# Gated cross-attention: the gated product and the residual sum kept in the context bank until the norm

### Which function is being tuned?

```python
# x: (32, 112, 512), memory: (32, 375, 256), all float32
memory_proj = einsum('bme,de->bmd', memory, W_mem)
scores = einsum('bnd,bmd->bnm', x, memory_proj) / sqrt(512)
attn = softmax(scores, axis=-1)
context = einsum('bnm,bmd->bnd', attn, memory_proj)
gate = sigmoid(einsum('bnf,df->bnd', concatenate([x, context], -1), W_gate) + b_gate)
fused = x + gate * context
out = fused * rsqrt(mean(square(fused), -1) + 1e-6) * norm_w
```

### What does the change do?

The gated product u and the residual sum h are written over the context columns in their PSUM bank instead of into SBUF, and the square and the norm read them there. So the next context products wait for the norm (`y_ready`) instead of for the gated product (`u_ready`). Inside a group the norm goes ahead of the bias add, and the square ahead of the split of the memory. At the end of a group the second q piece goes ahead of the gate products and the first scores ahead of the third q piece, with ScalarE and VectorE reordered to match. The end of the last group keeps its SBUF buffers (`late_u`, `late_h`).

```diff
-        z, h, y = work[:, 0:2], work[:, 2:4], work[:, 4:6]
-        u, squares = work[:, 6], work[:, 7]
+        z, late_h, y = work[:, 0:2], work[:, 2:4], work[:, 4:6]
+        late_u, squares = work[:, 6], work[:, 7]
...
-            def context(g, t, part=WHOLE, cols=ALL, bank=ctx_ps):
+            def context(g, t, part=WHOLE, cols=ALL, bank=ctx_ps, late=False):
                 pe.wait_ge(wmT_lo_ready, EC)
                 if t > 0 and part[0] == 0:
-                    pe.wait_ge(u_ready, TILES * g + t)
+                    pe.wait_ge(u_ready if late else y_ready, TILES * g + t)
...
                 else:
                     q_piece(g + 1, 0, 0)
+                    q_piece(g + 1, 0, 1)
                     gate_am(g, TILES - 1)
                     context(g, TILES - 1)
-                    q_piece(g + 1, 0, 1)
+                    score(g + 1, 0)
                     q_piece(g + 1, 1, 0)
-                    score(g + 1, 0)
...
-            def square(g, t, cols=ALL, i=0):
+            def square(g, t, cols=ALL, i=0, h=ctx_ps):
...
-                act.activation(squares[:, cols], h[:, t % 2, cols], ACT.Square, scale=D ** -0.5,
+                act.activation(squares[:, cols], h[:, cols], ACT.Square, scale=D ** -0.5,
...
                         exponentials(g, b)
+                    if b >= 3:
+                        square(g, b - 3)
...
                         split_mem(*after)
-                    if b >= 3:
-                        square(g, b - 3)
...
                     q_high(g + 1, 0, 0)
+                    square(g, TILES - 2)
+                    q_high(g + 1, 0, 1)
                     tanh(g, TILES - 1)
-                    q_high(g + 1, 0, 1)
+                    exponentials(g + 1, 0)
                     square(g, TILES - 1)
                     q_high(g + 1, 1, 0)
-                    exponentials(g + 1, 0)
...
-            def gate_context(g, t, cols=ALL, i=0, bank=ctx_ps):
+            def gate_context(g, t, cols=ALL, i=0, bank=ctx_ps, u=ctx_ps):
...
-            def fuse(g, t, cols=ALL, i=0):
+            def fuse(g, t, cols=ALL, i=0, u=ctx_ps, h=ctx_ps):
...
-                dve.scalar_tensor_tensor(out=h[:, t % 2, cols], in0=u[:, cols], scalar=0.5,
+                dve.scalar_tensor_tensor(out=h[:, cols], in0=u[:, cols], scalar=0.5,
...
-            def norm(g, t, cols=ALL):
+            def norm(g, t, cols=ALL, h=ctx_ps):
...
+                    if b >= 3:
+                        norm(g, b - 3)
                     if b >= 2:
                         add_bias(g, b - 2)
-                    if b >= 3:
-                        norm(g, b - 3)
...
+                else:
+                    gate_context(g, TILES - 2)
+                    amT_low(g, GROUP - 1)
+                    fuse(g, TILES - 2)
+                    q_low(g + 1, 0, 0)
                     norm(g, TILES - 2)
-                    for cols in HALVES:
-                        norm(g, TILES - 1, cols)
-                else:
-                    q_low(g + 1, 0, 0)
+                    q_low(g + 1, 0, 1)
                     add_bias(g, TILES - 1)
-                    norm(g, TILES - 2)
                     gate_context(g, TILES - 1)
-                    q_low(g + 1, 0, 1)
                     fuse(g, TILES - 1)
                     maximum(g + 1, 0)
                     q_low(g + 1, 1, 0)
```

More of the change, by code:

```diff
@@ L404, in group @@
                     for cols, bank in zip(HALVES, late_ps):
-                        context(g, TILES - 1, cols=cols, bank=bank)
+                        context(g, TILES - 1, cols=cols, bank=bank, late=True)
                 else:
                     q_piece(g + 1, 0, 0)
+                    q_piece(g + 1, 0, 1)
                     gate_am(g, TILES - 1)
                     context(g, TILES - 1)
-                    q_piece(g + 1, 0, 1)
+                    score(g + 1, 0)
                     q_piece(g + 1, 1, 0)
-                    score(g + 1, 0)
             def warm_up(products):
@@ L612, in group @@
                         split_mem(*after)
-                square(g, TILES - 2)
                 if last:
+                    square(g, TILES - 2, h=late_h[:, 1 - LAST_SLOT])
                     for i, cols in enumerate(HALVES):
@@ L617, in group @@
                     for i, cols in enumerate(HALVES):
-                        square(g, TILES - 1, cols, i)
+                        square(g, TILES - 1, cols, i, late_h[:, LAST_SLOT])
                 else:
                     q_high(g + 1, 0, 0)
+                    square(g, TILES - 2)
+                    q_high(g + 1, 0, 1)
                     tanh(g, TILES - 1)
-                    q_high(g + 1, 0, 1)
+                    exponentials(g + 1, 0)
                     square(g, TILES - 1)
                     q_high(g + 1, 1, 0)
-                    exponentials(g + 1, 0)
             group(0, False, first=True)
@@ L676, in gate_context @@
                                          op0=ALU.add, op1=ALU.mult).then_inc(u_ready, 1)
-            def fuse(g, t, cols=ALL, i=0):
+            def fuse(g, t, cols=ALL, i=0, u=ctx_ps, h=ctx_ps):
                 dve.wait_ge(x_loaded[t % X_SLOTS], 16 * x_slot_use(g, t))
                 dve.wait_ge(u_ready, TILES * g + t + 1 + i)
-                dve.scalar_tensor_tensor(out=h[:, t % 2, cols], in0=u[:, cols], scalar=0.5,
+                dve.scalar_tensor_tensor(out=h[:, cols], in0=u[:, cols], scalar=0.5,
                                          in1=x_rows[:, t % X_SLOTS, cols],
                                          op0=ALU.mult, op1=ALU.add).then_inc(h_ready, 1)
-            def norm(g, t, cols=ALL):
+            def norm(g, t, cols=ALL, h=ctx_ps):
                 dve.wait_ge(rstd_ready, TILES * g + t + 1)
                 dve.wait_ge(y_stored[t % 2], 16 * (y_slot_use(g, t) + 1))
-                dve.scalar_tensor_tensor(out=y[:, t % 2, cols], in0=h[:, t % 2, cols],
+                dve.scalar_tensor_tensor(out=y[:, t % 2, cols], in0=h[:, cols],
                                          scalar=rstd[:, t % 2:t % 2 + 1], in1=norm_w[:, cols], op0=ALU.mult, op1=ALU.mult).then_inc(y_ready, 1)
@@ L782, in group @@
                         wmT_low(0)
+                    if b >= 3:
+                        norm(g, b - 3)
                     if b >= 2:
                         add_bias(g, b - 2)
-                    if b >= 3:
-                        norm(g, b - 3)
-                amT_low(g, GROUP - 1)
-                gate_context(g, TILES - 2)
-                fuse(g, TILES - 2)
                 if last:
+                    amT_low(g, GROUP - 1)
+                    gate_context(g, TILES - 2, u=late_u)
+                    fuse(g, TILES - 2, u=late_u, h=late_h[:, 1 - LAST_SLOT])
                     for cols in HALVES:
@@ L793, in group @@
                     for i, cols in enumerate(HALVES):
-                        gate_context(g, TILES - 1, cols, i, late_ps[i])
+                        gate_context(g, TILES - 1, cols, i, late_ps[i], late_u)
                     for i, cols in enumerate(HALVES):
-                        fuse(g, TILES - 1, cols, i)
+                        fuse(g, TILES - 1, cols, i, late_u, late_h[:, LAST_SLOT])
+                    norm(g, TILES - 2, h=late_h[:, 1 - LAST_SLOT])
+                    for cols in HALVES:
+                        norm(g, TILES - 1, cols, late_h[:, LAST_SLOT])
+                else:
+                    gate_context(g, TILES - 2)
+                    amT_low(g, GROUP - 1)
+                    fuse(g, TILES - 2)
+                    q_low(g + 1, 0, 0)
                     norm(g, TILES - 2)
-                    for cols in HALVES:
-                        norm(g, TILES - 1, cols)
-                else:
-                    q_low(g + 1, 0, 0)
+                    q_low(g + 1, 0, 1)
                     add_bias(g, TILES - 1)
-                    norm(g, TILES - 2)
                     gate_context(g, TILES - 1)
-                    q_low(g + 1, 0, 1)
                     fuse(g, TILES - 1)
```

### What does the profiler show before the change?

One profiled execution on the slowest core, in us unless ns is written; L12 is line 12 of the kernel. 1 busy time (PEld: TensorE's weight loads), 2 busy tenths in 40 slices (PEclk: granted clock), 3 DMA queues, 4 the chain that ended last, 5 costly groups with the idle time before them and its releaser, 6 DMA issues.

```text
span 298.3 us, 4924 instructions
## 1 busy us (share of the span) xinstructions
PE 288.5 (97%) x1638; PEld 249.7 (84%) x1638; DVE 191.3 (64%) x327; ACT 172.4 (58%) x364; POOL 161.3 (54%) x132
## 2 busy tenths in 40 slices
PE   6999999999999999999999999999999999999992
PEld 2989888878899988878899988878889898888881
DVE  3787657877564257777674247777667335777755
ACT  4786666556547555657635555656644756555442
POOL 0001754858926544866953645584981953555302
PEclk9999999999999999999999999999999999999997
DMA  7998366646461732747562451756644332543001
GB/s 289 421 321 208 103 239 225 212 135 219 140 220 48 269 112 66 238 152 251 177 210 105 133 186 64 263 175 212 217 140 151 128 116 104 166 153 105 37 35 70
DMA packets 15426, 50.83 MB, mean 170 GB/s; under 512 B 1712, under 2 KB 1968, under 8 KB 15152
## 3 DMA queue, kind: packets, MB, share of 16 engines
q1 hardware_dynamic: 15408, 50.60, 50.5%
HBM read 43.25 MB, written 7.34 MB: 170 GB/s over the span
## 4 chain that ended last, share of the span: by engine, by line
PE 87%; DVE 5%; DMA 3%; ACT 2%; issue 1%; DVEq 0%; POOL 0%; POOLq 0%; SPq 0%
PE gate_ps L275 34%; PE ctx_ps L275 14%; PE am_bank L275 11%; PE q_ps L275 11%; PE score_ps L275 11%; PE pT_ps L315 3%; DVE work L682 2%; PE am_bank L332 2%; DMA mems_raw<-in_mems 2%; DMA xT_raw<-in_xT 1%; PE q_ps L424 1%; ACT work L513 1%; DVE top L648 1%; DVE pT_lo L636 1%; ACT pT_hi L481 0%
## 5 line engine op out<-in xcount | busy, mean ns | idle before, releaser
L820 POOL TENSOR_TENSOR memT_lo<-mems_raw,memT_hi 128x752 fp32r<-128x752 f32 x30 | 55.9, 1862 | 78.3 <-ACT memT_hi L481 78.3
L820 POOL TENSOR_TENSOR mem_lo<-mems_raw,mem_hi 128x768 fp32r<-128x768 f32 x30 | 56.3, 1877 | 3.4 <-ACT mem_hi L481 3.3
L275 PE MATMUL gate_ps<-wgx_hi,xT_hi 128*128 128x512 f32 x112 | 44.6, 398 | 0.0
L275 PE MATMUL gate_ps<-wgx_hi,xT_lo 128*128 128x512 f32 x112 | 43.9, 392 | 0.0
L275 PE MATMUL gate_ps<-wgx_lo,xT_hi 128*128 128x512 f32 x112 | 43.8, 391 | 0.0
L604 ACT ACTIVATE am<-am_bank,share 112x256 f32<-112x256 f32 x32 | 15.2, 476 | 46.3 <-PE am_bank L275 46.3
L682 DVE SCALAR_TENSOR_TENSOR work<-work,x_rows 128x512 f32<-128x512 f32 (+1 forms) x29 | 41.5, 1435 | 0.6
L636 DVE TENSOR_TENSOR pT_lo<-pT_ps,pT_hi 128x336 fp32r<-128x336 f32 x32 | 16.2, 508 | 35.7 <-ACT pT_hi L481 35.7
L690 DVE SCALAR_TENSOR_TENSOR work<-work,rstd,norm_w 128x512 f32<-128x512 f32 (+1 forms) x29 | 35.5, 1226 | 1.0 <-POOL rstd L881 1.0
L506 ACT ACTIVATE probs<-score_ps,shift 112x375 f32<-112x375 f32 x32 | 18.4, 575 | 23.6 <-DVE shift L650 23.6
L838 POOL TENSOR_TENSOR guarded<-meansq,eps 128x1 f32<-128x1 f32 x27 | 5.2, 191 | 47.3 <-ACT work L513 47.3
(11 more groups left out here) (101 smaller groups left out, 728.7 us busy)
## 6 DMA issues: line engine op xcount, KB each, us to landing
mems_raw<-in_mems SPq DMA_DIRECT2D x32, 760.0 KB, 4.5
x_rows<-in_x SPq DMA_DIRECT2D x28, 256.0 KB, 4.8
out<-work SPq DMA_DIRECT2D x27, 256.0 KB, 5.1
xT_raw<-in_xT SPq DMA_DIRECT2D x8, 640.0 KB, 5.7
xT_raw<-in_xT SPq DMA_DIRECT2D x4, 512.0 KB, 5.0
work<-in_wgT SPq DMA_DIRECT2D x1, 1024.0 KB, 6.3
x_rows<-in_wgT SPq DMA_DIRECT2D x1, 1024.0 KB, 10.8
wm_raw<-in_wm SPq DMA_DIRECT2D x1, 512.0 KB, 3.6
```

Source lines behind the costliest of these rows:

```text
L275: mm = pe.matmul(out, left, right, start=first and i == 0, stop=last and i == n - 1)
L820: return pool.tensor_tensor(out, in_, high.bitcast(F32), ALU.subtract)
```

### How fast was the old version?

| | |
|---|---|
| time, median of three runs | 299.85 us |
| the profiled execution: time, span of the core | 300.09 us, 298.3 us |
| TensorE (PE) busy | 288.5 us, 97% |
| VectorE (DVE) busy | 191.3 us, 64% |
| ScalarE (ACT) busy | 172.4 us, 58% |
| GpSimd (POOL) busy | 161.3 us, 54% |
| chain of work that ended last | PE 87%, DVE 5%, DMA 3%, ACT 2% |
| residual sum (L682), 29 passes | 41.5 us, mean 1435 ns |
| norm (L690), 29 passes | 35.5 us, mean 1226 ns |
| gated product (L675), 28 passes | 19.0 us, mean 677 ns |
| square (L513), 29 passes | 17.8 us, mean 615 ns |

### What happened to the run time?

New time over old: 0.9967, so close to no change.

The changed kernel took 300.61 us and the kernel before 301.49 us (medians of 21 runs each, 298.89 to 301.79 and 299.72 to 303.16); the ratio is 0.9967, with a 95% interval of 0.9952 to 0.9982. So the change makes the kernel faster by about 1.0 us.

What follows compares the result with a forecast made beforehand. The prediction took TensorE to bound the kernel, busy 288.5 of 298.3 us. Its terms, -0.5 to -0.8 and +0 to +0.9 us, summed to about -0.3 us, giving 299.5 us, range 298.8 to 300.8.

Steps and rivals of the forecast that it cites:

- The mechanism: In the groups, a shorter residual sum lets the square, pT_hi and pT_lo go earlier, winning perhaps 0.5 us on TensorE.
- first term: Attention products inside the groups wait less for pT_lo: -0.5 to -0.8 us.
- the most that can be won is about 0.8 us: Inside the groups, TensorE's only listed wait, attention products for pT_lo in three places, was taken as the ceiling: 0.8 us.
- The wait at the ends of the groups: At three group ends the last context products wait for the norm: a stall of 0 to 0.3 us.
- Inside the groups: Norm right behind pT_lo ends near 131.7, before the context weights load at 132.04: fits with 0.3 us to spare.
- The shorter passes: On VectorE, residual sum (1435 ns) and norm (1226 ns) come near 677 ns, with almost none of that on the path.
- The sum: Over the whole kernel, -0.5 to -0.8 us and +0 to +0.9 us give about -0.3 us.
- The strongest way to slower: Norm late by 0.5 us at three group ends and 0.05 us in some 15 steady stages: about 302 us.

### Why was the prediction wrong?

The prediction called no change the likeliest (-0.3 us, 299.5 us, 0.67 for within 0.3%); the kernel became faster by a ratio of 0.9967 (0.9952 to 0.9982), about 1.0 us. The mechanism was named rightly, and the size of its first term was not. That 300.61 us lies inside the forecast's range of 298.8 to 300.8 us says little: the range was set beside 299.85 us for the kernel before, which took 301.49 us when the two were timed together; 0.9967 of 299.85 us is 298.9 us, at the lower edge of the range.

- **The main cause.** In the sixth batch of three groups the residual sum, with both inputs in SBUF, ran beside a GpSimd pass and took 2.3 us; the square waited for it, the high and low parts of the transposed probabilities (pT_hi, pT_lo) came behind the square, and TensorE's attention products, which read them, started late. With one input in PSUM the sum takes 0.70 us, and that stage, from the sixth batch's transposes to the seventh's, falls from between 8.60 and 8.68 us to between 8.11 and 8.13 us: 1.53 us in three groups. With the gated product alone kept in the bank, and no order changed, the kernel took 0.9925 of the time before (0.9900 to 0.9949), and the stage 8.11 to 8.14 us; with the new orders alone, and both values in SBUF, it took 313.59 us beside 300.77 us.

- **The step that failed: "the most that can be won is about 0.8 us".** That was the sum of TensorE's listed waits for pT_lo, 0.8 us in three places, and the forecast took 0.5 to 0.8 us of it. But a listed wait runs from the recorded end of the matmul before it. Gate products start 0.23 us apart and are recorded 0.40 us long, so the first 0.17 us of a late start lie inside the record. In the second group the attention started 0.63 us after the last gate product where 0.23 is plain: 0.40 us lost, and 0.09 more up to the second product, where 0.23 was listed. The three waits cost about 0.5 us each, twice the listing. Shorter late starts are not listed on the matmuls at all: over all 32 batches the first two attention products started 2.2 us in all behind the plain spacing before and 0.3 us after, so 1.9 us was won where 0.8 us was thought to be the most. The waits listed on the weight loads, 5.2 us in 17 places, overstate it: what counts is when the matmuls start. The Trainium skill says in "Perfetto Trace Analysis", section "Tensor Engine Instruction (MATMUL, LD_WEIGHTS)", that the recorded end of a TensorE instruction is computed and not observed. No run here shows how the end is made; what the trace shows is that the records overlap by 0.17 us.

- **The wait at the ends of the groups: right in kind, at and just above the upper edge in size.** The forecast was that the last context products would wait for the norm, 0 to 0.3 us at three ends (in the second group the chain up to the norm was to end at about 154.3 us, where the context was to start). The ends grew by 0.28, 0.34 and 0.32 us. With the sixth tile kept in SBUF, so that this wait is gone, they are 14.5 us again as before the change. This wait is listed on the weight loads alone (0.9 us in two places, and 0.4 us in the third without a releaser), not on the matmuls.

- **Inside the groups: right.** The norm was to end 0.3 us ahead of the loading of the context weights; in the second group it ends at 131.90 and they are loaded at 132.40, 0.5 us ahead. No stage inside a group is longer after the change by more than 0.06 us.

- **The shorter passes: right.** The sum and the norm were to come near the 677 ns of the gated product; they take 699 and 745 ns. Of the 35.7 us that VectorE saves no more than 1.9 us was on the path, so almost none, as forecast.

- **The sum.** Forecast: -0.5 to -0.8 us for the wait for pT_lo, +0 to +0.9 us for the wait for the norm. Shown: -1.53 us in the three stages, +0.94 at the ends, and about -0.3 in small pieces elsewhere, which are mostly attention products of other batches that had started up to 0.1 us late; -0.86 us by the trace, without the difference of the openings. The strongest way to slower was the norm late by 0.5 us at each of the three ends and by 0.05 us in some 15 stages inside the groups: the ends came to 0.3 us each, and the stages inside did not wait. Without the new order at the ends it would have been worse: with the order of before there, the ends took 16.3 us and the kernel 304.68 us in one run, beside 300.77 us of the kernel before.

- Why the sum was long is shown by its own rows: in the kernel before it took 0.68 us where GpSimd was idle (at the ends of the groups) and 1.7 to 2.3 us beside most of its passes over the memory, and with one input in PSUM 0.69 us beside the same passes (with the product alone in the bank). The Trainium skill states it in "SBUF — State Buffer", section "Who interferes with whom": an instruction of VectorE with two SBUF inputs contends with a GpSimd instruction that reads SBUF, one with at most one SBUF input does not, outside VectorE's two-port modes. The traces agree, in all three cases.

### What carries over to other kernels?

When TensorE looks 97% busy, do not take its listed waits as the ceiling of a gain: compare the starts of its matmuls with their plain spacing, and a stage with its neighbours and with the same stage of other groups; here 8.60 us beside 8.18 us in the last group, and beside 8.1 to 8.2 us in the batches before and after, showed about half a microsecond per group where 0.25 was listed. A VectorE pass that reads two SBUF tensors beside GpSimd can be shortened by leaving one operand in PSUM, but the bank is then held longer: hold it only as far as the pass that gains (here up to the residual sum, ratio 0.9925) and not up to the end of the chain (ratio 0.9967).

### What did the runs show of the hardware that was not expected?

- The long sum does not share, it waits. GpSimd's pass ended at 128.76 us (126.93 + 1.83) and the sum, recorded from 127.03, at 129.30: 0.54 us later, somewhat less than the 0.68 us that the sum takes alone. In the next batch it was 136.90 (135.09 + 1.81) and 137.45 (135.73 + 1.72): 0.55 us; in the kernel before all 22 sums that met a pass ended 0.54 to 0.55 us after the end of one. The Trainium skill, in "SBUF — State Buffer", section "SBUF: two separate sides", speaks of a lock that one of the two engines holds for a whole instruction while the other is blocked; these ends agree with it.
- GpSimd gains as well: its low part of 1,280 columns of xT takes 2.96 us in the changed kernel, 3.41 before. It is still 3.41 us with the gated product alone in the bank, where the sum reads one SBUF tensor and the norm two, so this gain goes with the norm.
- The first q products run at two speeds. In three of the six profiled executions a run of four of them takes 0.48 us, from its start to that of the next four, in the three others mostly 0.85 us, and the first gate product comes at 9.5 to 9.6 or at 10.9 to 11.1 us, while the granted clock is shown as 1.00 (2.4 GHz) in both. Of the kernels with the orders of before, one had the short and one the long opening, so nothing in the change goes with it; the changed kernel's profile had the long one and that of before the short one, which makes the span of after the longer. What decides it stays open. It moves the time of one execution by more than the change does, and which openings the 21 timed runs of each kernel had is not recorded: the two profiled executions alone, 300.09 and 300.61 us, say the opposite of the 21 runs.
